# Constant matmuls on TensorE in front of waits in the first and last batches

### What does this kernel compute?

```python
x = x + attention(layernorm(x), Wqkv, Wo)          # rotary, causal, 16 heads of 16
xn = layernorm(x)
scores = softmax(xn @ Wg.T)                        # 16 experts in 4 groups
topi = top_k(masked to the best 2 groups, 4)
y = sum over topi of weight * (silu(xn @ W1) * (xn @ W3)) @ W2
z = (silu(xn @ Ws1.T) * (xn @ Ws3.T)) @ Ws2.T      # the shared expert
return x + y + z
```

### What does the change do?

A new function `keep_up(ps, n)` issues n matmuls of the bf16 constant `before_b` (128x128) with itself, repeated to 512 columns, into the bank that the step writes next, each with start and stop set, so that the step's own first matmul replaces what they left. `s_const` at 12 says that the constant has been written. Eight steps call it, each between `free_bank` and the wait for the operands, in the batches named: 78 + 28 + 13 products in the first two batches, and 6 + 8 + 10 + 34 + 18 in the last two. No other engine's program changes.

```diff
+            def keep_up(ps, n):
+                w.wait_ge(s_const, 12)
+                for _ in range(n):
+                    e.matmul(ps[:].rearrange("p (h k) -> p h k", h=4), before_b[:], before_b[:].unsqueeze(1).to_broadcast([P, 4, P]),
+                             start=True, stop=True, skip_group_check=True)
+
@@ raw_scores(b, j)
                 ps = free_bank(w, "maxima", b, f"m{j}")
+                if j == 0 and b < 2:
+                    keep_up(ps, (78, 28)[b])
                 w.wait_ge(d_stack[b % 2][half], 64 * (b // 2 + 1))
@@ maxima(b, k)
                     ps = free_bank(w, "maxima", b, f"mT{half}")
+                    if b == 0 and half == 1:
+                        keep_up(ps, 13)
                     w.wait_ge(s_max, 2 * UNITS * b + UNITS * (half + 1))
@@ mix(b, k)
                     ps = free_bank(w, "mix", b, "oT")
+                    if b == B - 1:
+                        keep_up(ps, 6)
                     w.wait_ge(s_o, 2 * b + 2)
...
                     ps = free_bank(w, "mix", b, "wo")
+                    if b == B - 1:
+                        keep_up(ps, 8)
                     w.wait_ge(s_oTn, b + 1)
@@ turn_hid(b, i, f)
                 ps = free_bank(w, "shared", b, f"h{i}{f}")
+                if b == B - 1 and (i, f) == (0, 0):
+                    keep_up(ps, 10)
                 w.wait_ge(s_hid[i], 2 * b + f + 1)
@@ down(b, i)
                 ps = free_bank(w, "shared", b, f"y{i}")
+                if b == B - 1 and i == 1:
+                    keep_up(ps, 34)
                 w.wait_ge(s_hidT[i], 2 * b + 2)
@@ route(b, k)
                 ps = free_bank(w, "route", b, "rank")
+                if b == B - 2:
+                    keep_up(ps, 18)
                 w.wait_ge(s_route, ROUTE * b + PICKED)
```

### What does the profiler show before the change?

The page is one execution under the profiler, slowest core; times in us unless marked ns, Lnnn a source line. Parts: engine busy times, 40 slices in busy tenths (PEclk is TensorE's granted clock), DMA queues, the critical chain, the costliest instruction groups (busy, mean ns, idle before and its releaser), DMA issues.

```text
span 869.8 us, 21067 instructions
## 1 busy us (share of the span) xinstructions
PE 753.9 (87%) x6078; PEld 680.6 (78%) x6109; DVE 697.9 (80%) x2394; ACT 493.9 (57%) x1284; POOL 511.4 (59%) x489
## 2 busy tenths in 40 slices
PE   3558999999999999999999868899999999999700
PEld 3546788888888888888887657899999999999600
DVE  4556788889898989898888688799889988888525
ACT  4335555565556565656555455577777776666500
POOL 4213343655665566656665656778777878878800
PEclk9669999999999999999999999999999999999955
DMA  3566643775677557754571287999999988887699
GB/s 121 133 181 184 168 155 119 223 223 154 181 223 226 163 174 218 242 156 156 180 199 60 74 256 234 216 202 192 194 194 175 158 144 143 138 140 112 74 394 382
DMA packets 115744, 157.92 MB, mean 182 GB/s; under 512 B 13488, under 2 KB 100016, under 8 KB 115632
## 3 DMA queue, kind: packets, MB, share of 16 engines
q1 hardware_dynamic: 88032, 115.52, 45.8%
q0 software_dynamic: 26736, 36.85, 23.5%
q10 hardware_dynamic: 864, 4.19, 1.2%
HBM read 74.55 MB, written 81.43 MB: 179 GB/s over the span
## 4 chain that ended last, share of the span: by engine, by line
PE 56%; DVE 14%; POOL 9%; DMA 8%; issue 8%; SPq 3%; ACT 2%; POOLq 0%; DVEq 0%; ACTq 0%
PE bank L706 28%; PE bank L964 9%; POOL rows_scr L1701 5%; PE bank L937 4%; DVE row_max L1298 3%; PE bank L774 3%; PE bank L790 3%; DMA acc<-acc_scr 3%; PE bank L746 2%; PE bank L952 2%; PE bank L953 2%; DMA kst<-qk_scr 2%; DMA acc_scr<-yb,tokens 1%; PE bank L713 1%; DMA qk_scr<-ropeds_lo 1%
## 5 line engine op out<-in xcount | busy, mean ns | idle before, releaser
L1712 POOL DMA_INDIRECT acc_scr<-yb,tokens x143 | 223.6, 1563 | 60.5 <-issue 27.2
L1701 POOL DMA_INDIRECT rows_scr<-xn,rows_of x128 | 126.0, 985 | 87.7 <-DVE rows_of L477 56.6
L706 PE MATMUL bank<-wexp,xbT_hi 128*128 (+1 forms) x572 | 149.7, 343 | 0.0
L1298 DVE TENSOR_REDUCE row_max<-bank 128x2 f32<-128x512 f32 (+1 forms) x192 | 127.3, 681 | 15.8 <-PE bank L750 15.4
L1068 ACT ACTIVATE probs<-bank 128x512 f32<-128x512 f32 x192 | 109.5, 602 | 25.4 <-PE bank L790 24.5
L964 PE MATMUL bank<-wexp,upT 112*128 (+3 forms) x572 | 120.2, 303 | 0.6 <-ACT yb L1180 0.6
L746 PE MATMUL bank<-kst,qst 112*128 112x256 f32 (+1 forms) x512 | 97.4, 296 | 19.8 <-DMA kst<-qk_scr 18.5
L746 PEld LDWEIGHTS bank<-kst,qst 112*128 112x128 f32 x512 | 79.7, 199 | 31.6 <-DMA kst<-qk_scr 20.2
L1686 POOL TENSOR_SCALAR_AFFINE_SELECT probs<-probs 128x1024 f32<-128x1024 f32 x64 | 70.8, 1106 | 44.7 <-ACT probs L1068 44.6
L706 PEld LDWEIGHTS bank<-wexp,xbT_hi 128*128 128x128 f32 x572 | 92.9, 190 | 0.0
L706 PE MATMUL bank<-wexp,xbT_lo 128*128 (+1 forms) x286 | 92.4, 323 | 0.0
(11 more groups left out here) (227 smaller groups left out, 2205.6 us busy)
## 6 DMA issues: line engine op xcount, KB each, us to landing
xb<-rows_scr SPq DMA_DIRECT2D x143, 138.0 KB, 3.4
qk_scr<-ropeds_hi SPq DMA_DIRECT2D x64, 256.0 KB, 2.4
qst<-qk_scr SPq DMA_DIRECT2D x64, 192.0 KB, 3.8
kst<-qk_scr SPq DMA_DIRECT2D x64, 192.0 KB, 4.0
acc<-acc_scr SPq DMA_DIRECT2D x12, 768.0 KB, 15.1
qk_scr<-ropeds_lo SPq DMA_DIRECT2D x32, 256.0 KB, 2.6
acc_scr<-zero SPq DMA_DIRECT2D x10, 768.0 KB, 4.9
st<-in_wexp SPq DMA_DIRECT2D x36, 152.0 KB
```

Of the source, the lines that this page charges most:

```text
L706: ins = e.matmul(region, stationary(s, k), moving(m, k), start=(j == 0), stop=(j == n - 1), skip_group_check=True)
L1298: e.tensor_reduce(row_max[:, half, h:h + n, i], view, AX.X, ALU.max).then_inc(s_max)
L1701: e.indirect_dma_start(rows_scr[:, :], bass.IndirectOffsetOnAxis(ap=rows_of[b % 2][:, i, r:r + 1].bitcast(U32), axis=0), x2[:, i, :], None ...
L1712: e.indirect_dma_start(acc_scr[j % NACC][:, :], bass.IndirectOffsetOnAxis(ap=tokens[j % NTOK][:].bitcast(U32), axis=0), yb[j % NYB][:], No ...
```

### What were the times without the change?

| | before |
|---|---|
| time, median of 3 | 869.35 us (868.62 to 870.8) |
| the profiled execution: time / span | 871.64 us / 869.8 us |
| TensorE matmul busy | 753.9 us, 87% of the span |
| TensorE weight load busy | 680.6 us, 78% |
| VectorE busy | 697.9 us, 80% |
| ScalarE busy | 493.9 us, 57% |
| GpSimd busy | 511.4 us, 59% |
| mean granted clock of TensorE | 0.953 |
| chain that ended last, by engine | TensorE 56%, VectorE 14%, GpSimd 9%, DMA 8%, issue 8% |

### Did it help?

The kernel now needs 1.4% more time.

The changed kernel takes 883.64 us against 870.84 us (medians of 10), a ratio of 1.0135 with a 95% interval of 1.0109 to 1.0160: slower by 11.8 us, 9.5 to 13.9. The profiled execution took 883.64 us with a span of 881.9 us. TensorE's matmuls are busy 789.3 us (89%) where they were 753.9, and its mean granted clock is 0.97 instead of 0.953. So the engine is busier, its clock is higher, and the program ends later.

What follows compares the result with a forecast made beforehand. It took TensorE to bound the late expert stage, and a chain with TensorE long idle the first batches. Front near zero, 5.5 us carried from the last batches: 869.35 + 5.5 = 874.9 us, between 869.5 and 879.

Steps and rivals of the forecast that it cites:

- The price: Every group of constant products: a queued product of 512 bf16 columns should cost about 0.21 us.
- the comparison of the 78 and the 28 ahead of the raw scores: First two batches: 78 products, 16.4 us, against a wait of 12.15 us; 28 products, 5.9 us, against 5.37 us.
- The 34: Last batches, directly ahead of the saturated expert stage: 7.1 us of products meet a 0.73 us wait, overrunning by 6.4 us.
- the small waits of the expert stage: Inside the expert stage, behind the overruns: these waits may absorb 1 or 2 us.
- some earlier overruns disappear in waits on VectorE: Last batches, ahead of the expert stage: some earlier overruns vanish in these waits; 5.5 us is carried to the end.
- The first two batches: Front: overruns set against full-clock gains of about 2.7 and 1.5 us; comes out near zero, 2 us either way.
- The last batches together: Last batches to the kernel's end: overruns, less what waits absorb, carry 5.5 us to the end.
- The other side of the prediction: Expert stage slack takes the overruns, half-clock front work is halved for 3 us: 866.3 us; faster by over 0.3%, chance 0.15.
- the warm clock: First batches: matmuls behind the products run at full clock, winning about 2.7 us of 5.37, then about 1.5 us.

### Why was the prediction right in its direction and half of the size?

The main cause is that the constant products outlast the waits in which they were put. TensorE works through its matmuls in order: the operands of the first raw scores landed at 31.31 us, and their matmuls began at 34.56, right behind the 78 products. So every product left over when the data land moves the next real matmul, and in the last batches little behind can catch up. With all eight groups kept but cut to their waits, 119 products of 195, the kernel took 870.63 us against 870.16 before; with all 195 it takes 883.64 against 870.84. The largest single term is the 34 products ahead of the last batch's second down product, 7.50 us in front of a wait of 0.73 us: alone they make the kernel 8.5 us slower (5.5 to 11.5), of which its trace shows 6.34 us at their place and 2.6 us between 600 and 700 us, whose cause is open.

The prediction said 874.9 us, 5.5 slower, and at most 879; measured are 11.8 slower. That products left over delay what stands behind them held. What failed is the sum made of it: only one overrun, that of the 34, was carried to the end. In the trace of the change the parts are 3.6 us from the first batches, 0.3 from the 6 and the 8 products in the last batch's `mix`, 1.8 from the 18 ahead of the last rank product but one and the 10 ahead of a transpose of `hid` in the last batch, and 6.3 from the 34, less 0.75 in the expert stage, and 0.8 in the final sums. Point by point:

- The price, 0.21 us a product, was right: 78 took 17.01 us, 0.218 each. So was the comparison of the 78 and the 28 ahead of the raw scores, the 34 and the 18 with their waits, except that the 28 overran nothing; the 13, the 6, the 8 and the 10 were not compared with any. The first raw scores came 4.35 us late, where about 4 were forecast; 3.2 of it is the overrun and 1.1 a later transfer.
- The 34: an overrun of 6.4 us directly ahead of the saturated stage was forecast. In the trace with these products alone, the instructions behind them moved by 6.34 us. This step held. That the small waits of the expert stage absorb 1 or 2 us is not settled: 0.75 us of the delay were gone in the trace of the change, 1.5 in the one with the last batches' products alone, and none by 600 us in the one with the 34 alone.
- The step that failed is "some earlier overruns disappear in waits on VectorE". It gave no time in the sum to the 18 products, which it had set 3.8 us against 2.06, and none to the 10, about 2.2 us against a wait of 0.91 us. They added 2.7 us: the rank product behind the 18 came 1.7 us later than the batches around it already were, and the transpose behind the 10 another 1.1 us, and only about 1 us of this was gone when the 34 began. Between 480 and 538 us TensorE's waits for VectorE's `hid` did not shrink, 3.4 us with the change against 3.0 before, for the VectorE work waited for started 5.5 to 6.6 us late itself. The one wait that took up delay was that ahead of the first transpose of expert rows, 2.44 us before and 0.51 with the change.
- The first two batches, forecast "near zero, 2 us either way", came out at the upper edge of that: with their products alone the kernel is 2.0 us slower (0.1 to 3.9). Against the one trace of the kernel before, the full clock gave 2.3 us in the first batch (2.7 forecast) and 1.4 in the second (1.5 forecast), and 0.9 us of delay were left. The rest of the 3.6 us arose in the third batch: 1.7 us as it ran longer at lower clock in that execution, and 0.85 at a transfer. The prediction had no term for these. In five of ten executions with these products alone the kernel took 869.71 to 871.12 us, around the median of the kernel before, and in five 873.99 to 874.32 us, so this part is no fixed cost.
- The last batches together were carried with 5.5 us, and this is the largest miss. With their products alone the kernel is 10.9 us slower (7.0 to 14.8). The trace of the whole change explains 8.4 of it at 528 us; in the one with these products alone the clock was low when the 34 began, 0.84 from 525 to 530 us, and they took 8.57 us instead of 7.50.

The other side of the prediction was that the expert stage has slack and swallows the overruns. It has little: there TensorE is busy 20.00 of 20 us from 740 to 760 us with the change as without it, and 11.2 of the 11.97 us are still there between 700 and 800 us.

The other half of the change, the warm clock, did not pay either. With the counts cut to the waits, the first two batches ran 3.44 us ahead of the kernel before by 72 us, where two executions without products in front were 0.72 and 1.83 us ahead as well. Then the third batch ran at a granted clock of 0.50 from 78 to 84 us, and a stretch from 520 to 525 us at 0.66, and the lead was gone by 528 us. Whether the full clock earlier makes these later stretches likelier is open. Such a stretch came in the third batch in some executions and not in others: without any products in the front the granted clock there was 0.78 in one trace and 1.00 in another.

The Trainium skill, page "TensorE: Matmul & The Clock Gate", section "Why this matters for your kernels", advises against idle gaps between bursts of matmuls, as the clock falls in them. The traces agree on the clock: 0.50 from 30 to 36 us with the gap idle, 1.00 with the gap filled. On the time the measurement decides: the filled gaps gave nothing that could be measured (870.63 against 870.16 us) when they were filled only as far as the waits, and 11.8 us were lost where they were filled too far.

### What carries over to other kernels?

Filler work on an in-order engine must end before its data land: price one filler, divide the wait of that very place by it, and round down. Fillers that outlast the wait cost up to the whole difference, while too few of them forgo only some of the gain. Check each place by its own wait in the trace: 34 products in front of a wait of 0.73 us cost 8.5 us, more than the 3.44 us that the filled front was ahead at its best. A delay ahead of several waits is not absorbed by their sum: a wait takes it up only if what is waited for is not late itself. And a warm clock is worth only what the critical chain spends in matmuls at half clock, and only if a later stretch doesn't fall back to it.

### What did the runs show of the hardware?

The moment at which the clock falls isn't fixed by the program. In three executions whose instructions are the same up to that point, the granted clock fell at 21.4, 22.6 and 23.4 us in the records, in one and the same idle stretch, and the third batch ran at full or at lower clock. By the steady batches the first two of them were 3.2 and 0.6 us ahead of the third, though nothing had been changed in front.

The times of the unchanged kernel spread from 866.86 to 873.91 us over 19 runs, with a mean granted clock of 0.956 in the shortest and 0.948 in the longest. With the products of the first two batches alone, the executions fell into two groups 3.8 us apart, the slower one at the lower mean clock. One trace of each therefore can't settle a difference of 2 us at the front, and a median of ten that falls between two groups says little more than that both occur.
